# A 32-batch transformer kernel: self-attention sums on four column tiles, cross-attention maxima in seven 128-row tiles, 125-row transfers in two parts

## What was changed

In L2a the sixteen products of a batch, each of one head's probabilities with its 8 values and a column of ones, become two sets of four products: 32 value columns (four heads) against the probabilities of four heads, and 32 columns of ones against the same. The four products of a set stand at four column positions of TensorE. The vector engine then takes each row's own head out of the four (`own_heads`) and divides (`divide`); the result has its features on the partitions, and the transposition of the result (`back`, `read_back`) and the copies of the values on POOL (`values`) are gone. In L2b the 896 query-heads form seven tiles of 128 instead of eight blocks of 112, which makes eleven reductions, the last of half size, and one transposition of the maxima instead of two. Tiles that lie across two groups of heads need keys with halves of the rows shifted by one group; these are loaded into a second buffer, `k_mix`. Transfers of 125 rows (the context in layer 1, the values of L2a and L2b) are issued as 112 and 13 rows. Some buffers of L2b are allocated earlier. Left out of the diff below: declarations of semaphores, and the removed calls on ACT and POOL.

```diff
@@ -777,7 +777,8 @@
 
 def load_held(sp, held, i):
     for k in range(2):
-        sp.dma_start(held["ctx"][k][:, :, :], i["ctx"][k]).then_inc(held["ctx_loaded"][k], 16)
+        for p0, p1 in ((0, 112), (112, KP)):
+            sp.dma_start(held["ctx"][k][p0:p1, :, :], i["ctx"][k, p0:p1]).then_inc(held["ctx_loaded"][k], 16)
     sp.dma_start(held["mask"][:, :], i["mask_q"]).then_inc(held["loaded"], 16)
     sp.dma_start(held["bias"][:, :], i["L1_bout"]).then_inc(held["loaded"], 16)
...
             def _(sp):
                 def load(b):
-                    sp.dma_start(ctx[b % 2][:, :, :], ctx_dram[b]).then_inc(ctx_loaded[b % 2], 16)
+                    for p0, p1 in ((0, 112), (112, KP)):
+                        sp.dma_start(ctx[b % 2][p0:p1, :, :], ctx_dram[b, p0:p1]).then_inc(ctx_loaded[b % 2], 16)
 
                 def turn_keys(b, w):
...
                         wait(pool, av_done, QT * (b - RC + 1))
-                        pool.wait_ge(ctx_loaded[b % 2], 16 * (b // 2 + 1))
+                        pool.wait_ge(ctx_loaded[b % 2], 32 * (b // 2 + 1))
                     if w == 0:
                         pool.tensor_tensor(c_hi[b % RC][0:KP, part, :], ctx[b % 2][:, part, :],
...
@@ -1922,52 +1924,65 @@
 
 def key_stacks(space, name, k_dram, v_dram):
 
-    G, R, RK = H // 4, 100, 3
+    G, R, RK = H // 4, 103, 3
     k_stack = [space.sb(f"{name}_kst{k}", [R, G, KEYS], BF16) for k in range(RK)]
+    k_mix = [space.sb(f"{name}_kmix{k}", [96, G - 1, KEYS], BF16) for k in range(RK)]
+    mix_loaded = [space.sem(f"{name}_mix_loaded{k}") for k in range(RK)]
     v_in = [space.sb(f"{name}_vin{k}", [KP, KT, D]) for k in range(RK)]
     k_loaded = [space.sem(f"{name}_k_loaded{k}") for k in range(RK)]
     v_loaded = [space.sem(f"{name}_v_loaded{k}") for k in range(RK)]
+    q_top = [space.sb(f"{name}_qst{k}", [R, HQ], BF16) for k in range(RK)]
+    probs = [space.sb(f"{name}_p{k}", [KP, HQ]) for k in range(6)]
+    p_sum = [space.sb(f"{name}_psum{k}", [KP, HQ]) for k in range(2)]
     pair_of_ones = float(np.uint32(0x3F803F80).view(np.float32))
 
     def load(sp, n):
         for r0, w in ((0, 0), (32, 1), (64, 0)):
             sp.dma_start(k_stack[n % RK][r0:r0 + 32, :, :],
                          k_dram[n, :, w, :].rearrange("(g r) n -> r g n", g=G)).then_inc(k_loaded[n % RK], 16)
-        sp.dma_start(v_in[n % RK][:, :, :], v_dram[n].rearrange("k (t d) -> k t d", d=D)
-                     ).then_inc(v_loaded[n % RK], 16)
+        for r0, w in ((0, 0), (32, 1), (64, 0)):
+            keys = k_dram[n, :, w, :].rearrange("(g r) n -> r g n", g=G)
+            sp.dma_start(k_mix[n % RK][r0:r0 + 16, :, :], keys[0:16, 1:G, :]).then_inc(mix_loaded[n % RK], 16)
+            sp.dma_start(k_mix[n % RK][r0 + 16:r0 + 32, :, :], keys[16:32, 0:G - 1, :]
+                         ).then_inc(mix_loaded[n % RK], 16)
+        for p0, p1 in ((0, 112), (112, KP)):
+            sp.dma_start(v_in[n % RK][p0:p1, :, :], v_dram[n, p0:p1].rearrange("k (t d) -> k t d", d=D)
+                         ).then_inc(v_loaded[n % RK], 16)
 
     def one_rows(eng, k):
         return eng.memset(k_stack[k][96:R, :, :].rearrange("r g n -> r (g n)").bitcast(F32), pair_of_ones)
 
-    return {"RK": RK, "k_stack": k_stack, "v_in": v_in, "k_loaded": k_loaded, "v_loaded": v_loaded, "load": load,
-            "one_rows": one_rows}
+    return {"RK": RK, "k_stack": k_stack, "k_mix": k_mix, "v_in": v_in, "k_loaded": k_loaded,
+            "mix_loaded": mix_loaded, "v_loaded": v_loaded, "load": load, "one_rows": one_rows,
+            "q_top": q_top, "probs": probs, "p_sum": p_sum}
 
 
 def narrow_heads_attention(nc, c, name, src, scale, bias, dst, stacks):
 
     G, GW = H // 4, 4 * S
-    P, PW = H // 2, 2 * S
-    R = 100
+    P, PW = HQ // 128, 128
+    R = 96 + P
     TK = KEYS // 3
     HALVES = 2 * KT
-    MAXU = 3 * P // 2
-    RK, RP = stacks["RK"], 6
-    k_stack, v_in, k_loaded, v_loaded = [stacks[k] for k in ("k_stack", "v_in", "k_loaded", "v_loaded")]
+    MAXU = (3 * P + 1) // 2
+    RK, RP = stacks["RK"], len(stacks["probs"])
+    k_stack, k_mix, v_in = [stacks[k] for k in ("k_stack", "k_mix", "v_in")]
+    k_loaded, mix_loaded, v_loaded = [stacks[k] for k in ("k_loaded", "mix_loaded", "v_loaded")]
 
...
 
 
-    MAXSLOT = (28, 31, 34, 2, 3, 7, 10, 14, 18, 20, 23, 25)
+    MAXSLOT = (28, 31, 34, 2, 4, 7, 11, 14, 18, 21, 24)
     EARLY = 3
     PLAN = [(MAXSLOT[n], "max", n, f"m{n % 2}", 2 if n < EARLY else 1) for n in range(MAXU)]
-    PLAN += [(1, "query", 0, "u", 2), (12, "out", 0, "u", -1), (21, "negmax", 0, "u", 1), (30, "negmax", 1, "u", 1)]
+    PLAN += [(1, "query", 0, "u", 2), (12, "out", 0, "u", -1), (29, "negmax", 0, "u", 1)]
     PLAN.sort(key=lambda x: x[0])
     PROLOGUE = [("query", 0, "u", 0), ("query", 0, "u", 1)]
     for n in range(MAXU + EARLY):
...
         PROLOGUE.append(("max", n % MAXU, f"m{n % 2}", n // MAXU))
-        if n % 6 == 5 and n < MAXU:
-            PROLOGUE.append(("negmax", n // 6, "u", 0))
+        if n == MAXU - 1:
+            PROLOGUE.append(("negmax", 0, "u", 0))
     BUFS = ("u", "m0", "m1")
 
...
     def planned(b):
 
-        return [(s, kind, k, f, b + d) for s, kind, k, f, d in PLAN if 0 <= b + d < B]
+        return [(s, kind, k, f"m{(MAXU * (b + d) + k) % 2}" if kind == "max" else f, b + d)
+                for s, kind, k, f, d in PLAN if 0 <= b + d < B]
 
...
         v_one = sp_.sb(f"{name}_vone", [KP, 32])
-        probs = [sp_.sb(f"{name}_p{k}", [KP, HQ]) for k in range(RP)]
-        p_sum = [sp_.sb(f"{name}_psum{k}", [KP, HQ]) for k in range(2)]
-        max3 = sp_.sb(f"{name}_max3", [PW, P, 2])
-        negmax = [sp_.sb(f"{name}_negmax{k}", [PW, R]) for k in range(2)]
-        delta = sp_.sb(f"{name}_delta", [R, 4])
+        max3 = [sp_.sb(f"{name}_max3{k}", [PW, P, 2]) for k in range(2)]
+        negmax = sp_.sb(f"{name}_negmax", [PW, R])
+        delta = sp_.sb(f"{name}_delta", [R, P])
         pair = sp_.sb(f"{name}_pair", [128, 2, S])
         recip = sp_.sb(f"{name}_recip", [128, S])
...
 
             r, k = divmod(n, 3)
+            if n == MAXU - 1:
+                return [(P - 1, 2, 0)]
             return [(2 * r + k, 0, 0), (2 * r + k, 1, 1)] if k < 2 else [(2 * r, 2, 0), (2 * r + 1, 2, 1)]
 
...
                             pe.wait_ge(q_step, 2 * n + 2)
                             pe.wait_ge(k_loaded[n % RK], 48 * (n // RK + 1))
+                        if k == 1:
+                            pe.wait_ge(mix_loaded[n % RK], 96 * (n // RK + 1))
                         for p, j, at in parts(k):
+                            keys = k_mix if p % 2 else k_stack
                             m = pe.matmul(ps[0:PW, at * 512:at * 512 + TK], q_top[n % RK][0:96, p * PW:(p + 1) * PW],
-                                          k_stack[n % RK][0:96, p // 2, third(j)], start=True, stop=True)
+                                          keys[n % RK][0:96, p // 2, third(j)], start=True, stop=True)
                     elif kind == "negmax":
-                        pe.wait_ge(negmax_ready, 2 * n + k + 1)
-                        m = pe.transpose(ps[0:R, 0:PW], negmax[k][:, :], c["ident"][0:PW, 0:PW])
+                        pe.wait_ge(negmax_ready, n + 1)
+                        m = pe.transpose(ps[0:R, 0:PW], negmax[:, :], c["ident"][:, :])
                     else:
                         pe.wait_ge(heads_ready, n + 1)
...
                     if t == 0:
-                        pe.wait_ge(v_loaded[b % RK], 16 * (b // RK + 1))
+                        pe.wait_ge(v_loaded[b % RK], 32 * (b // RK + 1))
                         wait(pe, acc_read, b)
                     pe.wait_ge(exp_done, HALVES * b + 2 * t + 2)
...
                         p = parts(k)[0][0]
                         v = ps[0:PW, :].rearrange("p (i n) -> p i n", i=2)[:, :, 0:TK]
-                        if k % 3 < 2:
-                            dve.tensor_reduce(max3[:, p, 0:1], v, AX.XY, ALU.max).then_inc(free[f], 1)
+                        if k == MAXU - 1:
+                            dve.tensor_reduce(max3[n % 2][:, p, 1:2], v[:, 0, :], AX.X, ALU.max).then_inc(free[f], 1)
+                        elif k % 3 < 2:
+                            dve.tensor_reduce(max3[n % 2][:, p, 0:1], v, AX.XY, ALU.max).then_inc(free[f], 1)
                         else:
-                            dve.tensor_reduce(max3[:, p:p + 2, 1], v, AX.X, ALU.max).then_inc(free[f], 1)
-                        if k % 6 == 5:
-                            half = k // 6
+                            dve.tensor_reduce(max3[n % 2][:, p:p + 2, 1], v, AX.X, ALU.max).then_inc(free[f], 1)
+                        if k == MAXU - 1:
                             dve.wait_ge(free[f], u + 1)
-                            dve.tensor_reduce(negmax[half][:, 96:R], max3[:, 4 * half:4 * half + 4, :], AX.X, ALU.max,
+                            dve.tensor_reduce(negmax[:, 96:R], max3[n % 2][:, :, :], AX.X, ALU.max,
```

(148 more changed lines are left out.)

9 lines of the change are left out of this document (2 added, 7 removed).

## What the kernel has to compute

```python
def _mha(xk, xv, xq, Wk, Wv, Wq, Wo, bo, masked):
    K = jnp.einsum('bse,hed->bhsd', xk, Wk)
    V = jnp.einsum('bse,hed->bhsd', xv, Wv)
    Q = jnp.einsum('bqe,hed->bhqd', xq, Wq)
    scores = jnp.einsum('bhqd,bhkd->bhqk', Q, K)
    sk = xk.shape[1]
    if masked:
        causal = jnp.triu(jnp.ones((xq.shape[1], sk), dtype=bool), k=1)
        scores = jnp.where(causal, -jnp.inf, scores)
    att = jax.nn.softmax(scores / jnp.sqrt(jnp.asarray(sk, scores.dtype)), axis=-1)
    out = jnp.einsum('bhqk,bhkd->bhqd', att, V)
    out = out.transpose(0, 2, 1, 3).reshape(out.shape[0], out.shape[2], -1)
    return jax.nn.relu(out @ Wo + bo)
a = _mha(inputs, inputs, inputs, Wk1, Wv1, Wq1, Wo1, bo1, masked=True)
a = _layernorm(inputs + a, g1, b1)
c = _mha(context_seq, context_seq, a, Wk2, Wv2, Wq2, Wo2, bo2, masked=False)
c = _layernorm(c + c, g2, b2)
f = jax.nn.relu(c @ Wf + bf)
return _layernorm(c + f, g3, b3)
```

## The kernel as it stood

| what | value |
|---|---|
| median of 3 executions (lowest to highest) | 3301.15 us (3298.35 to 3301.16) |
| the profiled execution's own time | 3300.37 us |
| its span in the profile | 3298.2 us |
| busy over the span: PE, PE weight loads, DVE, ACT, POOL | 92%, 63%, 69%, 53%, 57% |
| layer 1's attention, 800 to 1500 us of the span: PE busy of 700 us, clock, DMA share | 679.96 us, 1.00, 0.73 |
| 1860 to 1900 us (L2a): PE, DVE, ACT busy of 40 us; DMA share; GB/s | 38.57, 18.81, 21.37 us; 0.66; 245 |
| 2300 to 2700 us (L2b): PE, DVE, ACT, POOL busy of 400 us; DMA share; GB/s | 400.00, 361.38, 245.03, 327.71 us; 0.36; 94 |
| first and last weighted sum of L2a start at | 1791.6 and 2097.2 us |
| first and last weighted sum of L2b start at | 2146.1 and 2798.6 us |

### Its profile

The page is one execution under the profiler, slowest core; times in us unless marked ns, Lnnn a source line. Parts: engine busy times, 40 slices in busy tenths (PEclk is TensorE's granted clock), DMA queues, the critical chain, the costliest instruction groups (busy, mean ns, idle before and its releaser), DMA issues. The chain is left out here.

```text
span 3298.2 us, 75517 instructions
## 1 busy us (share of the span) xinstructions
PE 3033.1 (92%) x30694; PEld 2081.6 (63%) x30694; DVE 2286.5 (69%) x4214; ACT 1746.8 (53%) x2876; POOL 1876.9 (57%) x1054
## 2 busy tenths in 40 slices
PE   7978998999999999999988999799999999569969
PEld 5654546777777777777766777555555555336644
DVE  4556557888888888888854444589999997664455
ACT  3534335666666666666644454356666665225545
POOL 0004546777777777777743112178888887224326
PEclk9989998999999999999999999799999999689979
DMA  7741006767777777777632666533333331505500
GB/s 137 142 117 42 1 15 119 148 134 142 139 148 132 143 140 143 135 137 141 141 54 79 242 238 231 176 82 95 95 95 95 95 95 48 94 1 114 122 1 12
DMA packets 607384, 367.76 MB, mean 112 GB/s; under 512 B 462933, under 2 KB 566626, under 8 KB 606786
## 3 DMA queue, kind: packets, MB, share of 16 engines
q1 hardware_dynamic: 607042, 362.96, 48.8%
HBM read 174.41 MB, written 75.24 MB: 76 GB/s over the span
## 5 line engine op out<-in xcount | busy, mean ns | idle before, releaser
L1769 POOL TENSOR_TENSOR L_plo<-L_p,L_phi 128x1500 bf16<-128x1500 f32 x224 | 659.2, 2943 | 268.4 <-DVE L_phi L1852 268.4
L1715 ACT COPY L_ptlo<-L_lt 128x1536 bf16<-128x1536 bf16 x224 | 322.4, 1439 | 379.7 <-PE L_lt L1639 379.7
L2162 ACT ACTIVATE L2b_p<-L2b_score 125x448 f32<-125x448 f32 x768 | 378.8, 541 | 272.5 <-PE L2b_score L2075 271.5
L1653 PE MATMUL L_acc<-L_chi,L_pthi 125*128 125x128 bf16 x2688 | 462.1, 219 | 0.0
L1655 PE MATMUL L_acc<-L_chi,L_ptlo 125*128 125x128 bf16 x2688 | 461.4, 219 | 0.0
L1654 PE MATMUL L_acc<-L_clo,L_pthi 125*128 125x128 bf16 x2688 | 461.2, 219 | 0.0
L1841 DVE TENSOR_SCALAR_CACHE_REDUCE L_p<-L_score,L_cols 128x1500 f32<-128x1500 f32 x224 | 395.0, 1763 | 53.7 <-PE L_score L1631 53.6
L1852 DVE CAST L_phi<-L_p 128x1500 bf16<-128x1500 f32 x224 | 303.2, 1354 | 146.8 <-ACT L_p L1709 144.8
L1709 ACT ACTIVATE L_p<-L_p,L_least 128x1500 f32<-128x1500 f32 x224 | 346.5, 1547 | 67.9 <-DVE L_p L1841 62.8
L2205 POOL TENSOR_TENSOR L2b_psum<-L2b_p 125x896 f32<-125x896 f32 x128 | 266.8, 2085 | 130.2 <-ACT L2b_p L2162 127.9
L2232 DVE TENSOR_REDUCE L2b_max<-L2b_m 112x1 f32<-112x1000 f32 x256 | 300.5, 1194 | 17.2 <-PE L2b_m L2056 9.4
(11 more groups left out here) (658 smaller groups left out, 7029.6 us busy)
## 6 DMA issues: line engine op xcount, KB each, us to landing
L2b_kst<-L_keys SPq DMA_DIRECT2D x96, 375.0 KB, 5.6
L_ct<-L_ct SPq DMA_DIRECT2D x32, 768.0 KB, 6.0
L2a_ct<-L_ct SPq DMA_DIRECT2D x32, 768.0 KB, 14.9
L_ctx<-dram_ctx SPq DMA_DIRECT2D x32, 750.0 KB
L_keys<-L2a_kout SPq DMA_DIRECT2D x32, 750.0 KB, 7.9
L_values<-L2a_vout SPq DMA_DIRECT2D x32, 750.0 KB
L2b_vin<-L_values SPq DMA_DIRECT2D x32, 750.0 KB
L0x_ctx<-dram_ctx SPq DMA_DIRECT2D x32, 672.0 KB
```

What stands on the lines that cost most here:

```text
L1653: pe.matmul(acc, w_hi[0:KP, t, :], v_hi[0:KP, t, :], start=(t == 0), stop=False)
L1715: act.copy(pt_lo[g % 2][:, :, :], lt_ps[:, 0:KT * 128].rearrange("p (t q) -> p t q", t=KT)).then_inc(lo_read, 1)
L1769: pool.tensor_tensor(p_lo[g % 2][:, :, 0:KP], probs[g % RP][:, :].rearrange("q (t k) -> q t k", t=KT), p_hi[g % 2][:, :, 0:KP], ALU.subtra ...
L2162: act.activation(probs[t % RP][:, half * 2 * GW:(half + 1) * 2 * GW], score_ps[half][0:KP, 0:2 * GW], ACT.Exp).then_inc(exp_done, 1)
```

## Measured

Run time went down by 2.4%.

| what | before | after |
|---|---|---|
| median of the executions (lowest to highest) | 3300.8 us (3298.35 to 3301.16) | 3224.6 us (3220.8 to 3226.68) |
| the profiled execution's own time | 3300.37 us | 3220.80 us |
| its span in the profile | 3298.2 us | 3219.1 us |
| ratio of the times, 95% interval | | 0.9764 (0.9751 to 0.9776) |
| L2a, first to last weighted sum | 305.7 us | 249.5 us |

"Last weighted sum" counts the products with the columns of ones too: in L2b these start last at 2800.3 us before, 1.7 us behind the 2798.6 us of the products with the values, which give a loop of 652.5 us.

The account below looks back on a forecast made before the run. The prediction took TensorE to bound both loops of layer 2, and layer 1. From 3301 us it subtracted 40 us for L2a and 26 us for L2b, giving 3235 us, range 3212 to 3268 us.

Parts of the forecast that it names:

- TensorE bounds L2a: Self-attention loop of layer 2: TensorE, busy 38.57 of 40 us, sets the pace; vector and scalar engines busy about half.
- the shorter sums and the dropped transposition: L2a: sums from 2.0 to about 0.8 us a batch, transposition some 0.3 us; 45 us in 32 batches, kept as 40.
- the scalar engine's wait for the stores: L2a: wait for stores of the values, 27.4 us in 15 batches, should shrink with the parts; no separate gain given.
- the 1.4 us of the sum: L2a: gain taken per batch from shorter weighted sums and the dropped transposition, 45 us in 32 batches.
- a term that was too large: L2a: the gain from shorter weighted sums and the dropped transposition, 45 us, kept as 40 us.
- TensorE's lost work: L2b: TensorE loses 3 of 24 maxima matmuls and one transposition, 0.8 us a batch, 26 us in all.
- The feared 3 us a batch for late keys: L2b: six extra key transfers hold TensorE, 96 us against 66 gained, 3331 us; slower by over 0.2%: chance 0.05.
- No change was forecast for the split context loads: Layer 1: bound by TensorE with its context loads far ahead, so no change.

## Review

### Why the forecast time was right, and one of its reasons wrong

**The main cause.** The change gained 76 us, 3300.8 to 3224.6 us. In the profiled executions the self-attention loop (from its first to its last weighted sum, 31 periods of a batch) gave 56.2 us and the cross-attention loop 23.5 us. In the first, the cause is the store of the values from 125 rows: whole, it held the loop at 9.65 to 9.86 us a batch, with the old sums and with the new ones. With only these stores made whole again in the changed kernel, the loop went from 249.5 to 301.8 us and the total to 3280.8 us. The shorter weighted sums have a part of the gain only because the stores no longer stand in their way. How much is theirs depends on the order of counting: 6.6 us when they come first, 25.5 us on top of the split transfers.

**"TensorE bounds L2a" was the step that failed.** The prediction read it from 38.57 busy us of 40 and credited the shorter sums and the dropped transposition with 45 us, kept as 40. It named the scalar engine's wait for the stores and expected it to shrink, but gave the split transfers no time of their own. By the runs, the transfers in two parts alone took the loop from 305.7 to 275.0 us (total 3269.1 us), the sums alone only to 299.1 us (total 3297.1 us). On top of the split the sums were worth 25.5 us, 275.0 to 249.5 us, which is 0.82 us a batch and not the 1.4 us of the sum. That 3235 us lay near was in part luck: a term that was too large stood in for one that was missing. The profile before had the sign: the scalar engine waited for the store of the values 27.4 us in 15 batches, 1.8 us a batch. The DMA share of 0.65 at 239 GB/s looked like room, and the loop did run at 289 GB/s afterwards, but that room was not on the engines that the store used. TensorE's busy time hid the waits (208.77 us of 220 before), since a pipelined matmul counts until its modelled end and the mean granted clock was 0.94 there. With the shorter sums alone the pace hardly changed and the busy time fell to 186.94 of 220 us.

**The clock was a companion, not the cause.** The granted clock in the loop is 0.94 with whole stores and 1.00 (2.4 GHz) with the split ones. But with whole stores and a third buffer it was 0.98, and that loop took 301.6 us against 301.8 us with two buffers. As long as the transfers set the pace, a faster TensorE only waits longer.

**Why 112 + 13 rows and not two halves.** Parts of 63 and 62 rows made the kernel slower than ever, 3386.4 us with a loop of 398.8 us. The runs agree with this account: a transfer is dealt out evenly to as many DMA engines as the largest divisor of its number of rows, up to 16, and always begins at the same engine, so the fullest one limits the loop. The Trainium skill says the same in "DMA: Bandwidth & Descriptors", under "Why a DMA increments its semaphore by 16 and not by 1": the largest k up to 16 that divides the slowest dimension of both sides, on the lowest-numbered k engines for the transfers that SyncE issues. The traces here agree on the number of engines, though they do not name them. Beside the packets of 6000 and 6144 bytes a trace holds records of 4 bytes. If every engine of a transfer writes one at its end, their number in a batch is that of the engines by this account, 16 for the keys and 16 for the context included. It is: 37.1 with one store of 125 rows (the kernel before; 37 by the account), 42.1 with 63 and 62 (43), 46.9 with 100 and 25 (47), 60.2 with 112 and 13 (61). The number of packets under way at one time says the same (1815 to 2035 us): exactly five for 33% of the time before, exactly two for 39% with 63 and 62 rows, exactly ten for 17% with 100 and 25; in the changed kernel five and two have 2% each, and sixteen 47%. That the few engines are always the same ones is read from the times alone. Rows of the values hold 6 KB, and keys and context (750 and 768 KB in 16 shares) put 95 KB on every engine.

| store of the values | engines by this account | KB on the fullest engine, a batch | loop, us a batch |
|---|---|---|---|
| 112 + 13 | 16, 13 | 42 + 6 + 95 = 143 | 249.5 / 31 = 8.05 |
| 100 + 25 | 10, 5 | 60 + 30 + 95 = 185 | 267.3 / 31 = 8.62; with three buffers 252.0 / 31 = 8.13 |
| 125 | 5 | 150 + 95 = 245 | 301.8 / 31 = 9.74; with three buffers 301.6 / 31 = 9.73 |
| 63 + 62 | 9, 2 | 42 + 186 + 95 = 323 | 398.8 / 31 = 12.86 |

The last two rows give 245 KB / 9.74 us = 25.2 and 323 KB / 12.86 us = 25.1 KB in a microsecond, the same rate from two loads: the loop is limited by one engine's throughput. A single packet of 6 KB took 234 ns at the median in all these runs, which is 25.6 KB in a microsecond, so the fullest engine was busy for about 98% of the time by this estimate. "DMA: Bandwidth & Descriptors" of the Trainium skill gives a ceiling of 435 GB/s for the 16 engines together under "Specifications", by which one engine has an estimated 27.2 GB/s. The 25.2 KB/us here are 25.8 GB/s, a little under it. At that rate the 185 KB of the parts of 100 and 25 rows take 7.3 us, less than the changed kernel's 8.05 us, and a third buffer indeed brought this case from 8.62 to 8.13 us, while it did nothing for the 125 rows. So near 90% of one engine's throughput two buffers do not cover the delay of a store, and three nearly do. Where that delay arises was not measured.

**The cross-attention.** The prediction took 0.8 us a batch, 26 us, from TensorE's lost work, and not the 1.8 us a batch that the vector engine loses. Measured were 23.5 us, and 25.5 us with the maxima changed alone. That reading holds against the vector engine: with its reductions cut to half of their columns the loop went only from 630.7 to 628.6 us, and without the added key loads to 628.4 us. Both lie in the 628.1 to 630.9 us of kernels whose cross-attention is the same. The feared 3 us a batch for late keys did not come. How far the scalar engine and POOL have a part in the pace was not tried. What the prediction did not have is the start of the loop: with the maxima changed alone, and the loads and stores of the values whole, the time between the loops rose from 48.8 to 61.1 us, and the kernel gained only 11.8 us (3302.0 to 3290.2 us). In the whole change it is 48.4 us. With only the stores of the values whole it is 55.0 us, and with these in parts of 63 and 62 rows 65.0 us, so a part of this cost hangs on the stores; the rest was not separated.

**Layer 1.** No change was forecast for the split context loads, and none is seen: TensorE is busy for 291.76 us of 300 us before (800 to 1100 us) and 291.78 us after (803 to 1103 us). Over the same stretches the DMA share fell from 0.73 to 0.70, and no engine is seen waiting there for a load of the context.

**What the chain still holds.** With the exponentials of the self-attention moved behind the next cast on the scalar engine, the changed kernel took 3206.5 us and its loop 238.2 us, 7.68 a batch. TensorE had waited for the vector engine to free the key buffer, and the vector engine for the cast; these waits were on the path. Moving the weighted sums and what follows them later cost 24.7 us of loop instead.

### What to carry to other kernels

Before crediting a loop's gain to the engine that looks full, look for a row where any engine waits for a DMA, however far from that engine: here the limit showed as 1.8 us a batch on the scalar engine, and with it in place the shorter work on TensorE, forecast at 40 us, brought 6.6 us. A mean DMA share of 0.65, or even 0.51, does not say that transfers have room; work out the bytes on the fullest engine from the number of rows, and where that engine is the limit cut the transfer so that the large part has a multiple of 16 rows. Where the transfers have time to spare, as the context loads of layer 1, the cut gains nothing. To tell throughput from delay, add one buffer: if the wait only moves to another transfer, it is throughput.

### What the runs showed of the hardware

- Two transfers of 63 and 62 rows, the same 750 KB as one of 125 rows, made the loop 97.0 us longer (301.8 to 398.8 us); 112 and 13 rows made it 52.3 us shorter. The time to landing of the other transfers followed: for the context 15.1 us with the store whole, 7.7 us with 112 and 13 rows and 21.1 us with 63 and 62; for the keys 8.2, 3.6 and 11.4 us, all in the changed kernel. From the issues of DMAs, kernel before and then after (source and destination, KB each, median us from issue to landing):

```profile
L2a_ct<-L_ct SPq DMA_DIRECT2D x32, 768.0 KB, 14.9
L_keys<-L2a_kout SPq DMA_DIRECT2D x32, 750.0 KB, 7.9
```
```profile
L2a_ct<-L_ct SPq DMA_DIRECT2D x32, 768.0 KB, 7.7
L_keys<-L2a_kout SPq DMA_DIRECT2D x32, 750.0 KB, 3.6
```

- One DMA engine moved 25.1 to 25.2 KB in a microsecond when it was the limit, by the account above; a packet of 6144 bytes took 234 ns at the median.
- The number of 4-byte DMA records in a batch went with the rows of the store's parts: 37.1 for 125 rows, 42.1 for 63 + 62, 46.9 for 100 + 25 and 60.2 for 112 + 13, beside 37, 43, 47 and 61 by the account above.
- TensorE's granted clock fell to 0.75 on average in the loop that waited most for transfers (63 and 62 rows; TensorE busy for 169.19 of 220 us) and was 1.00 with parts of 112 and 13 rows, where it did not wait for them. Idle time alone does not give the clock: with the weighted sums moved later TensorE was busy for 190.97 of 220 us at 1.00, with whole stores and a third buffer for 182.47 us at 0.98, and with whole stores and two buffers for 187.68 us at 0.94.
